# A new table of positions for the small tasks of an attention block on one core

## The diff under test

The table `PLAN` is written anew: the same tasks, each once, at other positions. The order of the tasks on each engine follows from it, and so does the bank that a product gets by its number modulo 2. The positions of the groups for the maximum (`MAX_AT`), the number of banks and buffers, the operations and their engines stay.

```diff
--- before.py
+++ after.py
@@ -45,23 +45,25 @@
 
 
 PLAN = {
-    (0, 1): ["PV0", "PM1_0", "PM1_1"], (1, 2): ["SUM3", "MEAN1_0"], (1, 3): ["ADD0_1", "SQ1_0", "DIV3", "PV1"],
-    (2, 3): ["MEAN1_1", "PV2", "ADD0_2"], (3, 0): ["PS1_0"], (3, 3): ["SQ1_1", "PS1_1", "PV3", "PV4"],
-    (4, 0): ["ADD0_3"], (4, 1): ["O0"], (4, 3): ["VAR1_0", "ADD0_4"], (5, 1): ["PM2_0", "NORM1_0", "ADD0_5", "O1"],
-    (5, 2): ["NORM1_1"], (5, 3): ["VAR1_1", "PV5", "ZHI_0", "ZLO_0"], (6, 1): ["ADD0_6", "O2", "ZLO_1"],
-    (7, 0): ["PV6", "ZHI_1", "O3"], (7, 3): ["PM2_1", "PV7"], (8, 1): ["QK0"], (8, 2): ["SUM0"], (9, 0): ["PV8"],
-    (9, 3): ["PV9", "DIV0"], (10, 1): ["QK1", "PV10"], (10, 3): ["ADD1_1"], (11, 0): ["QK2", "ADD1_2"],
-    (11, 2): ["QK3"], (11, 3): ["ADD1_3"], (12, 1): ["SQ2_0", "MEAN2_0", "PV11"], (12, 2): ["ADD1_4"],
-    (12, 3): ["MEAN2_1", "PV12"], (13, 2): ["JOIN1", "PS2_0", "ADD1_5"], (14, 0): ["PS2_1"], (14, 1): ["PV13"],
-    (14, 2): ["SQ2_1"], (14, 3): ["PV14", "NM1", "ADD1_6"], (15, 0): ["V_0"], (15, 1): ["V_1"], (15, 3): ["PV15"],
-    (16, 2): ["V_2"], (17, 1): ["PV16", "SUM1", "ADD2_1"], (17, 3): ["PV17", "DIV1"], (18, 2): ["V_3", "ADD2_2"],
-    (18, 3): ["VAR2_0"], (19, 0): ["PV18", "ADD2_3", "NORM2_0"], (19, 1): ["VAR2_1"], (19, 3): ["PV19", "NORM2_1"],
-    (20, 1): ["W1_0", "ADD2_4"], (20, 3): ["W1_1"], (21, 1): ["W1_2", "ADD2_5"], (21, 3): ["PV20", "PV21"],
-    (22, 2): ["ADD2_6"], (22, 3): ["W1_3", "GELU"], (23, 0): ["QK4"], (23, 1): ["PV22", "PV23", "W2_0"],
-    (24, 0): ["QK5"], (25, 1): ["PV24", "DIV2", "SUM2"], (25, 3): ["PV25"], (26, 0): ["W2_1"], (26, 2): ["ADD3_1"],
-    (26, 3): ["ADD3_2", "ADD3_3", "W2_2"], (27, 0): ["PV26", "PV27", "ADD3_4"], (27, 2): ["W2_3"], (28, 0): ["QK6"],
-    (28, 2): ["PV28"], (28, 3): ["PV29"], (29, 2): ["ADD3_5"], (30, 0): ["JOIN0"], (30, 1): ["PV30", "NM0"],
-    (30, 3): ["PV31"], (31, 0): ["ADD3_6"], (31, 1): ["QK7"],
+    (0, 0): ["PV0"], (0, 1): ["PM1_0", "PM1_1"], (1, 1): ["SUM3"], (1, 2): ["ADD0_1"],
+    (1, 3): ["PV1", "PS1_0", "DIV3"], (2, 0): ["MEAN1_0"], (2, 2): ["MEAN1_1", "PV2", "ADD0_2", "SQ1_0"],
+    (2, 3): ["PV3", "ADD0_3", "PS1_1", "ADD0_4"], (3, 0): ["PV4", "SQ1_1"], (3, 2): ["PM2_0", "O0"],
+    (4, 0): ["VAR1_0", "ZLO_0"], (5, 0): ["PV5"], (5, 1): ["NORM1_0", "O1", "ADD0_5"], (5, 2): ["VAR1_1"],
+    (6, 0): ["NORM1_1", "O2", "ZHI_0"], (6, 1): ["O3", "ZHI_1", "ADD0_6"], (7, 2): ["PV6", "PV7"],
+    (8, 0): ["QK0", "ZLO_1"], (8, 2): ["PV8"], (8, 3): ["ADD1_1"], (9, 0): ["SUM0"], (9, 2): ["PM2_1", "PV9"],
+    (10, 1): ["QK1"], (10, 2): ["DIV0"], (10, 3): ["QK2"], (11, 0): ["PV10"], (11, 2): ["QK3"],
+    (12, 0): ["ADD1_2", "PV11"], (12, 1): ["MEAN2_0"], (12, 2): ["PV12"], (13, 0): ["MEAN2_1"], (13, 1): ["JOIN1"],
+    (13, 3): ["ADD1_3"], (14, 0): ["ADD1_4"], (14, 2): ["PV13"], (14, 3): ["ADD1_5", "PV14", "NM1", "SQ2_0"],
+    (15, 0): ["ADD1_6", "SQ2_1", "PS2_0", "PS2_1", "PV15", "ADD2_1"], (15, 1): ["V_0"], (15, 3): ["V_1", "ADD2_2"],
+    (16, 1): ["PV16"], (16, 3): ["V_2"], (17, 1): ["SUM1"], (17, 3): ["DIV1", "PV17"], (18, 2): ["V_3"],
+    (18, 3): ["VAR2_0"], (19, 0): ["PV18", "NORM2_0"], (19, 1): ["VAR2_1"],
+    (19, 3): ["ADD2_3", "PV19", "ADD2_4", "NORM2_1", "W1_0"], (20, 1): ["W1_1"], (20, 3): ["PV20"],
+    (21, 0): ["ADD2_5"], (21, 1): ["W1_2", "ADD2_6"], (21, 3): ["PV21"], (22, 3): ["GELU", "W1_3"],
+    (23, 0): ["PV22", "PV23"], (23, 1): ["W2_0"], (24, 0): ["QK4", "ADD3_1"], (24, 2): ["QK5"], (24, 3): ["W2_1"],
+    (25, 1): ["PV24"], (26, 0): ["DIV2", "SUM2", "ADD3_2"], (26, 1): ["PV25"], (26, 3): ["ADD3_3", "W2_2", "ADD3_4"],
+    (27, 1): ["W2_3"], (27, 2): ["ADD3_5"], (27, 3): ["PV26"], (28, 0): ["PV27"], (28, 2): ["ADD3_6", "PV28"],
+    (29, 1): ["QK6"], (29, 3): ["PV29"], (30, 1): ["JOIN0"], (30, 2): ["PV30"], (30, 3): ["NM0"], (31, 1): ["QK7"],
+    (31, 3): ["PV31"],
 }
 PRODUCTS = ("V_", "VAR", "QK", "MEAN", "O", "W1", "W2", "SUM", "NM")
 LN1 = ["MEAN1_0", "MEAN1_1", "VAR1_0", "VAR1_1"]
```

## The computation

```python
x_tok = jnp.transpose(x.reshape(B, C, H * W), (0, 2, 1))
res = layernorm(x_tok, norm_w, norm_b)
q = jnp.einsum('bsc,hcd->bshd', res, Q_W) + Q_b
k = jnp.einsum('bsc,hcd->bshd', res, K_W) + K_b
v = jnp.einsum('bsc,hcd->bshd', res, V_W) + V_b
scale = 1.0 / jnp.sqrt(jnp.float32(C))
qk = jnp.einsum('bshd,bthd->bhst', q, k) * scale
attn = jax.nn.softmax(qk, axis=-1)
o = jnp.einsum('bhst,bthd->bshd', attn, v)
o = jnp.einsum('bshd,hdc->bsc', o, O_W) + O_b
o = o + x_tok
m = layernorm(o, ln2_w, ln2_b)
m = jax.nn.gelu(m @ W1.T + b1, approximate=False) @ W2.T + b2
out = m + o
return jnp.transpose(out, (0, 2, 1)).reshape(B, C, H, W)
```

## Where the time went without the edit

| | before |
|---|---|
| time, median of 3 | 2495.7 us |
| profiled execution | 2494.32 us, span 2492.2 us |
| granted TensorE clock, mean | 0.972 of full speed |
| TensorE matmul busy | 2243.2 us (90%) |
| GpSimd busy | 1852.3 us (74%) |
| VectorE busy | 1695.2 us (68%) |
| ScalarE busy | 1562.2 us (63%) |
| chain that ended last | PE 67%, DVE 17%, ACT 11%, issue 4% |

### Profiler output for the unedited kernel

How to read it: one execution, slowest core, us unless ns; L and a number is a source line. 1 busy time by engine, 2 the same in 40 slices (tenths; PEclk the granted TensorE clock), 3 DMA queues, 4 the chain that set the end, 5 groups by cost and what they waited for, 6 DMA issues and landing times.

```text
span 2492.2 us, 31801 instructions
## 1 busy us (share of the span) xinstructions
PE 2243.2 (90%) x11856; PEld 708.2 (28%) x11856; DVE 1695.2 (68%) x1460; ACT 1562.2 (63%) x2657; POOL 1852.3 (74%) x529
## 2 busy tenths in 40 slices
PE   5698998999999998999999999898998989899788
PEld 3222332323223232332323223232322323233222
DVE  6765767767676676767676676666667667676765
ACT  2466666757666666666666666666666666666464
POOL 2487979788796987879798796987878798797200
PEclk7799999999999999999999999999999999999999
DMA  3111011111111111111111101212111121101101
GB/s 85 26 43 43 25 36 60 27 60 43 47 30 35 54 41 60 32 34 54 26 60 43 54 24 40 63 26 60 39 41 40 26 60 43 60 8 36 43 1 51
DMA packets 65733, 104.58 MB, mean 42 GB/s; under 512 B 23856, under 2 KB 24624, under 8 KB 65584
## 3 DMA queue, kind: packets, MB, share of 16 engines
q1 hardware_dynamic: 65584, 102.57, 14.4%
HBM read 35.14 MB, written 16.78 MB: 21 GB/s over the span
## 4 chain that ended last, share of the span: by engine, by line
PE 67%; DVE 17%; ACT 11%; issue 4%; POOL 0%; DMA 0%; DVEq 0%; ACTq 0%
PE aux_ps L694 30%; PE pv L694 16%; PE scores_t L694 14%; DVE maxima L570 11%; ACT expo L504 8%; PE scores_q L694 7%; DVE x L546 2%; DVE x L555 2%; ACT aux_ps L449 1%; ACT k_hi L476 1%; DVE exp_sum L334 1%; DVE k_lo L562 1%; DVE q_lo L562 1%; ACT q_hi L476 0%; ACT attended L457 0%
## 5 line engine op out<-in xcount | busy, mean ns | idle before, releaser
L504 ACT ACTIVATE expo<-scores_t 128x512 f32<-128x512 f32 x2048 | 1141.9, 594 | 541.1 <-PE scores_t L694 531.8
L334 POOL TENSOR_TENSOR exp_sum<-exp_sum,expo 128x2048 f32<-128x2048 f32 x300 | 1357.9, 4526 | 61.2 <-ACT expo L504 34.0
L570 DVE TENSOR_REDUCE maxima<-scores_q 128x3 f32<-128x1536 f32 x695 | 1187.0, 1708 | 306.5 <-PE scores_q L694 302.8
L694 PE MATMUL scores_t<-q_stack,k_stack 97*128 97x512 f16 x2048 | 722.6, 389 | 102.5 <-ACT expo L504 76.8
L334 POOL TENSOR_TENSOR exp_sum<-expo 128x2048 f32<-128x2048 f32 x60 | 271.4, 4523 | 394.9 <-ACT expo L504 394.9
L694 PE MATMUL pv<-expo,v_tok 128*32 128x512 f32 x4096 | 550.4, 622 | 0.0
L694 PEld LDWEIGHTS scores_t<-q_stack,k_stack 97*128 97x128 f16 x2048 | 182.5, 97 | 789.5 <-ACT expo L504 460.7
L694 PE MATMUL scores_q<-k_hi,q_hi 32*128 32x512 f16 x2023 | 276.8, 389 | 96.6 <-DVE maxima L570 90.0
L694 PEld LDWEIGHTS scores_q<-k_hi,q_hi 32*128 32x128 f16 x2023 | 74.3, 91 | 370.1 <-issue 347.9
L694 PE MATMUL aux_ps<-pair_sum,mean_ones 128*128 128x512 f32 x256 | 141.6, 637 | 15.3 <-POOL pair_sum L320 13.2
L694 PEld LDWEIGHTS pv<-expo,v_tok 128*32 128x32 f32 x4096 | 89.0, 110 | 195.6 <-issue 145.3
(11 more groups left out here) (91 smaller groups left out, 1921.4 us busy)
## 6 DMA issues: line engine op xcount, KB each, us to landing
x<-in_x_dram SPq DMA_DIRECT2D x16, 1024.0 KB, 4.8
q_stack<-q_hi SPq DMA_DIRECT2D x256, 64.0 KB, 2.0
k_stack<-k_hi SPq DMA_DIRECT2D x256, 64.0 KB, 2.0
y<-in_x_dram SPq DMA_DIRECT2D x16, 1024.0 KB, 5.0
out_dram<-y SPq DMA_DIRECT2D x32, 512.0 KB, 2.8
k_stack<-k_lo SPq DMA_DIRECT2D x128, 64.0 KB, 2.0
q_stack<-q_lo SPq DMA_DIRECT2D x128, 64.0 KB, 2.0
expo<-in_L_conv_W_dram SPq DMA_DIRECT2D x2, 256.0 KB, 4.0
```

The costliest lines, as they stand in the source:

```text
L334: add(exp_sum[:], first, expo[:, t % RING], ALU.add).then_inc(tiles_added, 1)
L504: nc.scalar.activation(expo[:, s % RING, j, :], scores_t[:, (COL_TILES * s + j) % BANKS_T, :], ACT.Exp, scale=SCALE).then_inc(exp_ready, 1)
L570: nc.vector.tensor_reduce(maxima[:, at:at + n], {"q": scores_q, "t": scores_t}[banks][:, 0:n, :], AX.X, ALU.max).then_inc(max_ready, 1)
L694: return nc.tensor.matmul(dst, lhs, rhs, start=start, stop=stop, skip_group_check=True)
```

## Timing with the edit

New time over old: 0.9774, so faster.

The kernel after takes 2440.03 us, the median of 4 runs (2437.74 to 2440.72), against 2496.05 us before; the ratio is 0.9774, 95% interval 0.9757 to 0.9791. That is 56.0 us less, where 2478 us was forecast with 2454 us as the lower bound. It is faster, and by over three times the 18 us of the forecast.

What follows compares the result with a forecast made beforehand. TensorE was taken to bound the kernel, busy for 2243.2 of 2492.2 us. From 2495.7 us, 21 us of filled waits came off and 3 us for new collisions were added: 2478 us, range 2454 to 2504 us.

Steps and rivals of the forecast that it cites:

- That TensorE's work does not change and only its idle time can move: Whole kernel: TensorE is busy for 2243.2 of 2492.2 us, its work stays the same, so only idle time can change.
- That the gain is a quarter to a third of the waits for the maxima, 1.3 us of 4.6 us an image: TensorE's waits for VectorE's maxima: more even filling cuts 4.6 us an image by 1.3 us, 21 us over 16 images.
- That the waits for exponentials stay nearly as they are, since ScalarE's tasks keep their sizes: TensorE's waits for ScalarE, 68.7 us between 110 and 2350 us: left nearly unchanged, with work still beside the table loads.
- That W2_1, four matmuls of the MLP, fills the hole behind QK5: Positions 97 to 100 of 128, where TensorE stood 0.51 and 1.18 us: W2_1's matmuls, pipelined to 1.9 us, fill them.
- The costs that the forecast named against the gain: New empty stretches, clumped additions and squares, QK4 moved: half a microsecond or more an image each, 2507 us; slower 0.24.

## Looking back

### Why the prediction was right in direction and wrong in size

**The main cause.** The gain is TensorE's idle time, which fell from 11.3 to 7.4 us a step on average over the 14 middle steps, while its work stayed the same (2243.2 and 2247.3 us busy in all). The largest part is one block: with the new positions of QK4, QK5, W2_1, W2_3, SUM2, DIV2, PV22, PV23 and PV25 to PV27 alone, the kernel took 2464.63 us against 2496.55, so 31.9 of the 56.0 us. In the old order, positions 97 to 100, behind QK5, held score matmuls alone, and TensorE stood for 0.51 us until an exponential and 1.18 us until a reduction had given banks back. With all new positions of slots 12 to 31, this block among them, the gain was 41.6 us, and the tasks of slots 0 to 11 on top of that bring the last 14.4 us. The second cause is in them: SUM0, the product that sums the exponentials, stood ahead of the last addition that it needs. Exchanging it with PV8 behind it gave 13.6 us alone; in the trace of that run 0.58 us of the 1.24 us by which a step shrank is idle time, and 0.61 us is half of the time that TensorE spent less at a granted clock of 0.5. That SUM0 is most of the 14.4 us was not tested apart. The other tasks of slots 0 to 11 nearly cancel in the trace: with the tasks of these slots alone at new positions, TensorE's idle time fell by 1.64 us a step in slots 0 to 3 and rose by 1.82 us in slots 4 to 7. SUM0's wait went there too, but a wait of 0.83 us for GpSimd came up at the next sum, SUM1, and that kernel took 2492.87 us against 2495.81, no measurable gain.

The Trainium skill, "Perfetto Trace Analysis", Optimization Strategy, reads the same gap repeating on the engine that should be saturated as a possible sign of too few or wrongly sized buffers. Here the gap repeated in every step, and a third of all idle time went with the number of banks and buffers left as it was, so the order of the queue is worth a look before buffers are added. No run here adds buffers.

**That TensorE's work does not change and only its idle time can move: right.** In eight versions of the table the length of a step, less its idle time and less half of the time at a granted clock of 0.5, is 135.2 to 135.9 us.

**That the gain is a quarter to a third of the waits for the maxima, 1.3 us of 4.6 us an image: the step that failed.** That holes are filled was right; what they are worth was taken from one kind of wait. The waits for the maxima fell by 0.26 us a step (3.91 to 3.65), a fifth of the 1.3 us. The other 3.6 us of the 3.9 us lie in what the sum left out or put at nothing: waits for exponentials 1.85 us (4.31 to 2.46), gaps under 0.15 us 1.26 us (1.98 to 0.72), waits of the sums for GpSimd 0.52 us (1.09 to 0.57). That all idle time fell by 34%, close to the forecast's share, is luck, as the waits that the share was meant for fell by 7%. The trace before showed that the base was too small: the one hole behind QK5 is 0.51 + 1.18 = 1.69 us an image, more than the 1.3 us booked for everything.

**That the waits for exponentials stay nearly as they are, since ScalarE's tasks keep their sizes: wrong.** They fell by 26.4 us in the whole span (76.8 to 50.4), those for the maxima by 6.0 us. With two banks for the score tiles TensorE can be only two tiles ahead, so in a stretch without other work it runs into ScalarE's 0.594 us a tile as well as into the reduction. Both waits belong to one hole: with the block of slots 22 to 28 alone moved, the first fell by 7.0 us and the second by 14.5 us. In the whole change the waits for the maxima came back elsewhere, with 1.67 us a step in slots 4, 5 and 7, where there were none.

**SUM0 was not in the forecast.** Its wait stood in the profile as 15.6 us of "issue", 11 times, up to 1.5 us, and was passed over as if nothing were waited for. The timeline shows GpSimd's addition ending at 718.72 us and SUM0 starting at 718.82.

**That W2_1, four matmuls of the MLP, fills the hole behind QK5: true of the new table, but W2_1 alone does not make the gain.** W2_1 alone in that place gave 2519.11 us, 23 us slower than before. The place it came from became the hole (0.10 to 1.47 us in slot 26), so no idle time was gained, and the time at a granted clock of 0.5 rose from 2.9 to 5.4 us a step, which is the larger part of the loss. What gained was the block moved together: QK4 and QK5 half a slot to a slot later, W2_1 behind them, and PV25 and SUM2 later into slot 26, where W2_1 came from. Which of these are needed is not shown.

**The costs that the forecast named against the gain were real and too small.** The newly thin stretches, which in the new table are positions 17 to 19 and 26 to 29, brought idle time in slots 4 to 7, which rose from 0.54 to 2.36 us a step. QK4's move away from ScalarE's table loads left 0.13 us of idle time in slot 23. GpSimd's new positions, additions bunched together among them, cost 0.3% in TensorE's old order (2501.64 us against 2495.81); in the new order they were not tried apart.

**TensorE's clock had no term in the forecast, and it took part of the gain back.** In steps 1 to 14 the granted clock was 0.5 for 2.9 us a step before and for 4.9 us after. In the kernel after, a stretch with SUM3 in it, the last of the four sums, made its matmuls 1.93 and 1.94 us long, where the same eight and eight took 1.06 and 1.07 us before, at full clock. The one step after without such a stretch took 142.5 us, those with one 144.3 to 144.7, and those with two 145.7 to 146.4. The Trainium skill, "TensorE: Matmul & The Clock Gate", Terms, puts the penalty at the throttled time times the share of the clock withheld; for one stretch of 3.41 us at 0.5 that is an estimate of 1.7 us, and the kernel after comes near it, with 1.8 to 2.2 us between its one step with none and the steps with one. It does not hold everywhere: in the kernel before, steps with the stretch in slot 3 alone took 147.7 to 147.8 us and steps with none 147.6, as the idle time in slot 8 behind it, the wait of SUM0, shrank from 1.6 to 0.1 us.

### What to carry to other kernels

When engines walk in order with few banks between them, price a reordering by the idle time of the bounding engine place by place, with all reasons for waiting together, and not by one row of the waits: two releasers often end parts of the same hole. A task moved into a hole opens one where it came from, so the work between two waits is better levelled over a whole block. A row "issue" with long single waits deserves a look at what the other engines finished just before it.

### What the runs showed of the hardware that was not expected

The clock's half-rate stretches depend on the order in a way that reaches far from the edit. With W2_1 alone moved in slots 24 to 26, SUM3 in slot 1 fell into a stretch at 0.5 in 11 of 14 steps, where in the kernel before this happened in 1, though TensorE's idle time in slots 0 to 3 was 4.10 us in both. A window of the kernel before (view of windows), with the granted clock, PEclk, in the third column from the end:

```profile
core 0: us, PE busy (x) PEld busy (x) DVE busy (x) ACT busy (x) POOL busy (x), PEclk, DMA share, GB/s
795.35:798.76 3.41, 3.41 (x20) 0.87 (x16) 1.36 (x1) 0.52 (x1) 0.00 (x0) 0.50 0.00 0
```

and one of the kernel after:

```profile
810.38:813.79 3.41, 3.41 (x16) 0.66 (x16) 1.25 (x1) 0.00 (x0) 2.33 (x2) 0.50 0.43 106
```

The first follows the hole behind QK5 (0.51 and 1.18 us idle), the second four waits of 0.42 to 0.55 us ahead of SUM3 and at it. TensorE is busy for the whole of either window and only slower. Why one order draws such a stretch and another with the same waits does not stays open. Runs of one kernel can differ along with it: with the tasks of slots 0 to 11 alone moved, ten runs went from 2474.56 to 2507.61 us as the mean granted clock went from 0.979 to 0.962, while 16 runs of the kernel before stayed within 2492.26 to 2498.55.
